# A graph layer with nucleus attention: the level of each selection from sums over the sorted candidates

### Which function is being tuned?

```python
# N = 3327 rows, 256 wide; run for STEPS = 2
def _top_p_attention(X, W1, W2, W3):
    logits = (X @ W1.T @ W2.T) @ (X @ W3.T).T
    probs = softmax(logits, axis=-1)
    idx = argsort(-probs, axis=-1)
    sp = take_along_axis(probs, idx, axis=-1)
    keep_sorted = cumsum(sp, axis=-1) - sp < 0.9          # TOP_P
    A = probs * mask(keep_sorted)
    return A / maximum(A.sum(-1, keepdims=True), 1e-12)

R = (S + I) / rowsum                                      # S: 3327 x 3327
for n in range(STEPS):
    A = _top_p_attention(Xa, W1, W2, W3)
    Xf = R @ Xf
    Xa = A @ Xa
    Z = Z + Xf @ U1[n].T + Xa @ U2[n].T
h = layernorm(X + Z)                                      # then a mixture of 8 experts, top 2
```

### What does the change do?

In step 0 the window holds 40 candidates and not 32. The level `v`, the mass kept and the clipping value are worked out from three sums over the sorted window, straight after it, and they are put in tiles of their own (`lev`, `sinv`). What the loop alone needs (`digest`, the brackets `hiF`, `loF`, the state `st`) leaves the common path: its starting values are written by GpSimd (`brackets`, and four copies in `aim`, which now writes the aimed level straight into `tF`), and `digest` and the old `level` run only inside the loop. The loop itself is moved behind `sums` and `last_probe`, and in step 1 `nv`, which ScalarE's `steep` waits for, is written as soon as the level is known. Inside the loop of step 1 a pass over the tile on VectorE makes M again.

```diff
-WIN0 = 32
+WIN0 = 40
...
+                def brackets(s, i):
+
+                    p = i % 2
+                    pool.memset(st[:, p, 0:1], TOP)
+                    pool.memset(st[:, p, 1:3], 0.0)
+                    pool.memset(st[:, p, 3:4], 1.0)
+                    if s == 0:
+                        total = S[:, i % 4:i % 4 + 1]
+                        pool.memset(tF[:, p, 0:1], TOP)
+                        pool.memset(tF[:, p, 1:2], 0.0)
+                        pool.memset(hiF[:, p, 0:1], TOP)
+                        pool.memset(hiF[:, p, 1:2], 0.0)
+                        pool.tensor_scalar(loF[:, p, 0:1], total, (1 - TOP_P) * 0.9 / NP, None, ALU.mult)
+                        pool.tensor_scalar(loF[:, p, 1:2], total, 0.95, None, ALU.mult).then_inc(b_ok, 1)
...
                     fresh()
+                    pool.wait_ge(a_ok, T + i - 1)
+                    brackets(1, i)
...
+                    pool.tensor_copy(hiF[:, p, 0:1].bitcast(I32), hi[:, 0:1])
+                    pool.tensor_copy(hiF[:, p, 1:2], hi[:, 1:2])
+                    pool.tensor_copy(loF[:, p, 0:1].bitcast(I32), lo[:, 0:1])
+                    pool.tensor_copy(loF[:, p, 1:2], lo[:, 1:2])
...
-                    pool.tensor_copy(aimed[:, p:p + 1].bitcast(I32), q(4)).then_inc(g_ok, 1)
-
+                    pool.tensor_copy(tF[:, p, 0:1].bitcast(I32), q(4)).then_inc(g_ok, 1)
+
+                for i in range(T):
+                    reach(pool, a_ok, i - 1)
+                    pool.wait_ge(e_ok, i + 1)
+                    brackets(0, i)
...
-                def window(C, W, TT, Fh):
-
-                    link(dve.tensor_reduce(c(1), C[:, G8 - 1:NC8:G8], AX.X, ALU.max))
+                def candidates(e, p):
+
+                    link(dve.scalar_tensor_tensor(M[:, :], e, tF[:, p, 0:1], e, ALU.is_lt, ALU.mult, accum_out=c(6)))
+                    for t in range(NP // CW):
+                        last = dve.max(CE[:, p, t * G8:(t + 1) * G8], M[:, t * CW:(t + 1) * CW])
+                    link(last)
+
+                def window(p, W, TT, Fh):
+
+                    C, v = CE[:, p, :], lev[:, p, 0:1]
+                    dve.tensor_reduce(c(1), C[:, G8 - 1:NC8:G8], AX.X, ALU.max)
                     for r in range(W // G8):
                         link(dve.max(U[:, r * G8:(r + 1) * G8], C))
                         if r < W // G8 - 1:
                             link(dve.match_replace(C, U[:, r * G8:(r + 1) * G8], C, 0.0))
+                    dve.tensor_tensor(c(3), U[:, W - 1:W], c(1), ALU.max)
                     link(dve.tensor_tensor_scan(cum[:, 0:W], ones[:, 0:W], U[:, 0:W], Fh, ALU.mult, ALU.add))
-                    link(dve.scalar_tensor_tensor(wv[:, 0:W], cum[:, 0:W], TT, U[:, 0:W], ALU.is_ge, ALU.mult))
-                    dve.tensor_reduce(c(2), wv[:, 0:W], AX.X, ALU.max)
-                    link(dve.tensor_tensor(c(3), U[:, W - 1:W], c(1), ALU.max))
-                    dve.tensor_tensor(new[:, 3:4], c(2), c(3), ALU.is_le)
-                    link(dve.tensor_tensor(new[:, 0:1], c(2), c(3), ALU.max))
-                    link(dve.scalar_tensor_tensor(wv[:, 0:W], U[:, 0:W], new[:, 0:1], U[:, 0:W], ALU.is_gt, ALU.mult,
-                                                  accum_out=c(4)))
-                    link(dve.scalar_tensor_tensor(wv[:, 0:W], U[:, 0:W], new[:, 0:1], U[:, 0:W], ALU.is_ge, ALU.mult,
+                    link(dve.scalar_tensor_tensor(wv[:, 0, 0:W], cum[:, 0:W], TT, U[:, 0:W], ALU.is_ge, ALU.mult))
+                    link(dve.tensor_reduce(v, wv[:, 0, 0:W], AX.X, ALU.max))
+
+                def digest(p, W, TT, Fh):
+
+                    v, t, state = lev[:, p, 0:1], tF[:, p, :], st[:, p, :]
+                    dve.tensor_tensor(new[:, 3:4], v, c(3), ALU.is_le)
+                    link(dve.tensor_tensor(new[:, 0:1], v, c(3), ALU.max))
+                    dve.scalar_tensor_tensor(wv[:, 1, 0:W], U[:, 0:W], new[:, 0:1], U[:, 0:W], ALU.is_gt, ALU.mult,
+                                             accum_out=c(4))
+                    link(dve.scalar_tensor_tensor(wv[:, 2, 0:W], U[:, 0:W], new[:, 0:1], U[:, 0:W], ALU.is_ge, ALU.mult,
                                                   accum_out=c(5)))
                     link(dve.tensor_scalar(new[:, 1:3], sm[:, 4:6], Fh, None, ALU.add))
-
...
-                def any_row(x):
-
-                    link(dve.tensor_scalar(fl[:, 0:1], x, 0.0, None, ALU.is_gt))
...
+                def any_row():
+
                     link(dve.transpose(flT[:, :], fl[:, :]))
...
                 def select(s, i):
 
                     p, e, total, TT = i % 2, e_of(s, i), S[:, i % 4:i % 4 + 1], c(0)
+                    v, W, Fh = lev[:, p, 0:1], WIN if s else WIN0, tF[:, p, 1:2]
                     fresh()
                     dve.wait_ge(e_ok, s * T + i + 1)
-                    dve.tensor_scalar(loF[:, 0:1], total, (1 - TOP_P) * 0.9 / NP, None, ALU.mult)
-                    dve.tensor_scalar(loF[:, 1:2], total, 0.95, None, ALU.mult)
                     link(dve.tensor_scalar(TT, total, TOP_P, None, ALU.mult))
                     if s == 0:
-                        window(CE[:, p, :], WIN0, TT, zer[:, 0:1])
-                        dve.tensor_copy(hiF[:, 0:1], new[:, 0:1])
-                        dve.tensor_copy(hiF[:, 1:2], new[:, 2:3])
-                        link(dve.tensor_copy(st[:, :], new[:, :]))
+                        dve.wait_ge(b_ok, i + 1)
+                        window(p, W, TT, Fh)
+                        link(dve.tensor_tensor(fl[:, 0:1], v, c(3), ALU.is_le))
                     else:
                         dve.wait_ge(g_ok, i + 1)
-                        dve.tensor_copy(tF[:, 0:1], aimed[:, p:p + 1])
-                        dve.memset(hiF[:, 0:1], TOP)
-                        dve.memset(hiF[:, 1:2], 0.0)
-                        dve.memset(st[:, 0:1], TOP)
-                        dve.memset(st[:, 1:3], 0.0)
-                        link(dve.memset(st[:, 3:4], 1.0))
-                        below(e, p, total, TT)
-                    any_row(st[:, 3:4])
-
+                        candidates(e, p)
+                        link(dve.tensor_tensor(Fh, total, c(6), ALU.subtract))
+                        window(p, W, TT, Fh)
+                        dve.tensor_scalar(nv[:, p:p + 1], v, -STEEP, None, ALU.mult).then_inc(v_ok, 1)
+                        link(dve.tensor_tensor(c(8), Fh, TT, ALU.is_ge))
+                        link(dve.tensor_scalar(fl[:, 0:1], v, c(3), c(8), ALU.is_le, ALU.max))
+                    any_row()
+                    dve.scalar_tensor_tensor(wv[:, 1, 0:W], cum[:, 0:W], TT, U[:, 0:W], ALU.is_lt, ALU.mult, accum_out=c(4))
+                    dve.scalar_tensor_tensor(wv[:, 2, 0:W], U[:, 0:W], v, U[:, 0:W], ALU.is_gt, ALU.mult, accum_out=c(5))
+                    link(dve.scalar_tensor_tensor(wv[:, 3, 0:W], U[:, 0:W], v, ones[:, 0:W], ALU.is_equal, ALU.mult,
+                                                  accum_out=c(9)))
+                    dve.tensor_scalar(c(10), c(4), v, Fh, ALU.add, ALU.add)
+                    dve.tensor_tensor(c(11), c(4), c(5), ALU.subtract)
+                    link(dve.tensor_scalar(c(9), c(9), 1.0, None, ALU.max))
+                    dve.reciprocal(c(9), c(9))
+                    link(dve.scalar_tensor_tensor(c(10), total, 1e-12, c(10), ALU.mult, ALU.max))
+                    dve.tensor_scalar(lev[:, p, 1:2], c(11), v, c(9), ALU.add, ALU.mult)
+                    link(dve.reciprocal(sinv[:, p:p + 1], c(10)))
+
+                def search(s, i):
+
+                    p, e, total, TT = i % 2, e_of(s, i), S[:, i % 4:i % 4 + 1], c(0)
+                    W, Fh, t, hi, lo = WIN if s else WIN0, tF[:, p, 1:2], tF[:, p, :], hiF[:, p, :], loF[:, p, :]
                     with dve.While(still):
                         fresh()
+                        if s == 1:
+                            dve.wait_ge(m_ok, i + 1)
+                        link(dve.tensor_scalar(TT, total, TOP_P, None, ALU.mult))
+                        digest(p, W, TT, Fh)
                         for _ in range(HALVINGS):
-                            link(dve.tensor_scalar(c(6), hiF[:, 0:1].bitcast(I32), 0.5, None, ALU.mult))
-                            link(dve.scalar_tensor_tensor(tF[:, 0:1].bitcast(I32), loF[:, 0:1].bitcast(I32), 0.5,
...
+                        candidates(e, p)
+                        link(dve.tensor_tensor(Fh, total, c(6), ALU.subtract))
+                        window(p, W, TT, Fh)
+                        digest(p, W, TT, Fh)
+                        link(dve.tensor_scalar(fl[:, 0:1], st[:, p, 3:4], 0.0, None, ALU.is_gt))
+                        any_row()
+                        level(s, i)
+                        if s == 1:
+                            link(dve.tensor_scalar(M[:, 0:N], e[:, 0:N], lev[:, p, 0:1], STEEP, ALU.subtract, ALU.mult))
                     fresh()
...
-                    dve.tensor_scalar(c(7), c(4), v, c(6), ALU.mult, ALU.mult)
```

(87 more changed lines are left out.)

### What does the profiler show before the change?

How to read it: one execution, slowest core, us unless ns; L and a number is a source line. 1 busy time by engine, 2 the same in 40 slices (tenths; PEclk the granted TensorE clock), 3 DMA queues, 4 the chain that set the end, 5 groups by cost and what they waited for, 6 DMA issues and landing times. The chain is left out here.

```text
span 2621.2 us, 32476 instructions
## 1 busy us (share of the span) xinstructions
PE 2064.2 (79%) x9702; PEld 1575.0 (60%) x9702; DVE 1745.1 (67%) x6051; ACT 1077.8 (41%) x1493; POOL 699.3 (27%) x1872
## 2 busy tenths in 40 slices
PE   5899977999997798689898999999843232249996
PEld 4677756777775586467766776667632222226554
DVE  4666676666667652688988899888988847213332
ACT  4333322333332224666777667776742001012211
POOL 0000000000000001556655566556643000443333
PEclk9999988999999899799999999999966665569998
DMA  3111111111111112111111111111000063223332
GB/s 111 40 57 57 57 42 44 57 57 57 57 57 42 44 57 88 47 49 55 48 61 61 47 46 61 61 48 54 25 5 9 4 222 139 75 77 60 58 56 36
DMA packets 64347, 152.64 MB, mean 58 GB/s; under 512 B 7105, under 2 KB 48513, under 8 KB 63617
## 3 DMA queue, kind: packets, MB, share of 16 engines
q1 hardware_dynamic: 53136, 135.58, 16.1%
q0 software_dynamic: 10992, 14.61, 3.3%
HBM read 123.36 MB, written 26.81 MB: 57 GB/s over the span
## 5 line engine op out<-in xcount | busy, mean ns | idle before, releaser
L472 PE MATMUL bank<-Xf,adj 128*128 128x257 f32 x1352 | 360.9, 401 | 0.0
L472 PE MATMUL bank<-X,adj 128*128 128x257 f32 x1352 | 349.1, 387 | 0.0
L440 PE MATMUL bank<-Xa,AT 128*128 128x256 f32 x1352 | 326.0, 384 | 7.1 <-ACT AT L542 7.1
L440 PE MATMUL bank<-X,AT 128*128 128x256 f32 x1352 | 326.9, 383 | 0.0
L533 ACT COPY L<-bank 128x512 f32<-128x512 f32 (+1 forms) x416 | 189.6, 509 | 323.1 <-PE bank L489 322.9
L472 PEld LDWEIGHTS bank<-Xf,adj 128*128 128x128 f32 x1352 | 256.6, 197 | 100.0 <-issue 64.5
L542 ACT ACTIVATE AT<-bank 128x512 f32<-128x512 f32 (+1 forms) x364 | 195.9, 568 | 270.7 <-PE bank L428 269.5
L472 PEld LDWEIGHTS bank<-X,adj 128*128 128x128 f32 x1352 | 246.7, 190 | 90.3 <-issue 56.9
L428 PE MATMUL bank<-ident,E 128*128 128x128 f32 x1040 | 161.4, 284 | 154.0 <-DVE E L810 140.8
L344 POOL TENSOR_SCALAR pm<-S 128x1 f32<-128x1 f32 x26 | 7.2, 277 | 1031.3 <-ACT E L564 1023.5
L440 PEld LDWEIGHTS bank<-Xa,AT 128*128 128x128 f32 x1352 | 250.1, 193 | 37.6 <-ACT AT L542 8.2
(11 more groups left out here) (341 smaller groups left out, 3683.2 us busy)
## 6 DMA issues: line engine op xcount, KB each, us to landing
adj<-in_adjT SPq DMA_DIRECT2D x104, 832.0 KB, 4.5
xgs<-xg SPq DMA_DIRECT2D x59, 129.0 KB, 2.0
h_dram<-hb SPq DMA_DIRECT2D x52, 128.0 KB, 2.0
W1e<-in_W1e SPq DMA_DIRECT2D x1, 4096.0 KB, 22.2
W2e<-in_W2e SPq DMA_DIRECT2D x1, 4096.0 KB, 31.5
Xf<-in_x SPq DMA_DIRECT2D x1, 3328.0 KB, 12.4
hx<-h_dram SPq DMA_DIRECT2D x26, 128.0 KB, 2.2
xs<-h_dram SPq DMA_DIRECT2D x1, 3328.0 KB, 12.8
```

The lines of the kernel that those rows point to most:

```text
L440: last = pe.matmul(psA[:, 0:D], AT[:, n % NAT, y, :], (Xa1[:, jt, :] if s else X0[:, jt, 0:D]), start=(jt == 0), stop=(jt == T - 1))
L472: last = pe.matmul(psR[n % 2][:, 0:D + 1], adj[:, j // HALF, j % HALF, :], (X0 if n < T else Xf1)[:, j, :], start=(j == 0), stop=(j == T - 1))
```

### How fast was the old version?

| | before |
|---|---|
| median of 3 runs (lowest to highest) | 2626.08 us (2623.1 to 2628.55) |
| the profiled execution, its own time | 2623.28 us |
| its span in the trace | 2621.2 us |
| PE busy, whole span | 2064.2 us (79%) |
| DVE busy, whole span | 1745.1 us (67%) |
| ACT busy, whole span | 1077.8 us (41%) |
| POOL busy, whole span | 699.3 us (27%) |

### What was expected?

The prediction took TensorE to pace step 0 and VectorE step 1, with TensorE the limit there after the change. Gains of 70 us (loops), 46 us (step 1) and 5 us (last tiles) made 121 us: 2505 us, range 2465 to 2565.

### What happened to the run time?

New time over old: 0.9704, so faster.

| | before | after |
|---|---|---|
| median (lowest to highest) | 2627.32 us (2623.1 to 2628.66) | 2548.91 us (2548.21 to 2549.71) |
| ratio, 95% interval | | 0.9704 (0.9688 to 0.9721) |
| span of the profiled run | 2621.2 us | 2546.5 us |
| DVE busy, whole span | 1745.1 us | 1590.2 us |
| POOL busy, whole span | 699.3 us | 812.0 us |

A forecast was written before the change was run, and what follows sets the result against it.

The forecast's parts named there:

- Both loops of step 0 would go: Step 0: 40 candidates close both tiles left open at 32, chance 0.7; both loops go, saving about 70 us.
- What a loop costs: Step 0: each loop stops TensorE some 32 us, plus 3 us for its clock; one that stays runs some 4 us longer.
- TensorE's clock: Step 0, around a loop: clock granted at 0.81 costs at most 11 us more, of which 3 us were taken.
- Step 1: 2 us a tile, 46 us in all: Step 1: VectorE's tile loses about 4.5 us net, TensorE becomes the limit; 2 us per tile over 23 tiles, 46 us.
- nv sent out early: Step 1: nv goes out right after the level, ahead of 7 us of bookkeeping, flag and loop branch; ScalarE's steep waits for it.
- GpSimd's aim 1 us later: Step 1: GpSimd's aim comes about 1 us later, a cost allowed for in the 2 us gained per tile.
- The last tiles, 5 us: Last tiles, with no diffusion beside them: 4.5 us gained each, less about 4 us per loop left there, 5 us net.

### Why the prediction came out high on the gain

The forecast was 2505 us (2465 to 2565), faster; measured were 2548.91 us. The gain was forecast at 121 us and is 78.4 us, 74.7 us between the two profiled spans. There step 0's loops gave 31.1 us of the 70 forecast and the steady tiles of step 1 27.5 of 46; the last tiles gave 2.2 us more than forecast, and 9.0 us came in stretches for which nothing was forecast.

**Main cause of the measured time.** Two things give most of it. One of the two loops that VectorE ran in step 0, each over a tile with a row left open, is gone: with the 40 candidates alone in the kernel before, the time fell by 31 us (2591.91 us, ratio 0.9877). And VectorE, which set the pace of step 1, has less to do in each tile: the time of a tile, from one `keep` to the next, went from 36.89 to 35.76 us, 27.5 us over the steady tiles. With 6.55 us of small copies put back on VectorE, all else as changed, it went to 37.94 us, TensorE waited 2.2 us a tile for the kept tile, and the kernel took 2624.64 us (ratio to before 1.0004; that the two times meet is chance, as one loop of step 0 is still gone there and each tile of step 1 is longer than before).

**Both loops of step 0 would go: the step that failed.** The forecast took a row that stays open to need more than 32 candidates, and gave 0.7 that 40 close both tiles. One tile closed, and one did not: TensorE still waited 36.1 us there. 48 candidates left it open as well. With the bound from the eighth largest of each column group left out in step 0, the loop went and the time fell to 2512.06 us. The loop's condition has two parts, the last of the window and that bound; the forecast weighed only the first, though the code has both on one line.

**What a loop costs.** Forecast 35 us for each, about 4 us more for one that stays. Right: 34.1 us came back where the loop went, and the one that stayed holds TensorE 36.1 us, 31.9 before. From the level to the loop's first halving pass VectorE takes 8.5 us there, 4.3 before: the new sums come first, and `digest` is now done inside the loop. The forecast put 3 us of the 35 down to TensorE's clock, from a mean of 0.81 granted around a loop; the loop that went gave back 2.2 us more than the 31.9 us that TensorE had waited for it.

**Step 1: 2 us a tile, 46 us in all.** The mechanism was right and the size off: 1.13 us a tile and 27.5 us. Of these, 21 tiles at 1.13 us make 23.7; the rest comes mainly from four tiles of before that took 37.2 to 39.0 us. VectorE's tile without its waits on others went from 36.89 - 0.56 = 36.3 us to 35.76 - 2.35 - 2.94 - 0.27 = 30.2 us, 6.1 us less and not the 4.5 that were forecast; 1.2 us of it is the idle time at the loop's condition before nv, which vanishes with the loop moved behind `last_probe`. So VectorE hands the pace to TensorE, as foreseen. But TensorE has 33.2 us of work and still waits 2.5 us a tile for ScalarE's evictions (1.5 for logits, 1.0 for the transposed tile), 3.4 us before. The forecast let 1.3 us of those waits stay (36.9 - 2.0 - 33.6, where 712.28 of 780 gives 33.7 and not 33.6); 2.5 stayed. The other 5.0 us of VectorE's 6.1 became its own waits. Whether ScalarE's passes between its evictions are what keeps those 2.5 us stays open.

**nv sent out early.** The forecast named nv, the value that ScalarE's pass `steep` waits for, beside VectorE's shorter tile as a source of the gain. By itself it isn't one: with nv early and VectorE's tile long the tile took 37.94 us. And with nv written behind the sums, 3.6 us later, the time of the changed kernel is the same (2549.85 us), since ScalarE reaches steep only 6.9 us after nv. Another 3.3 us later, as far behind its level as before, where ScalarE waited 1.05 us a tile for it, it was not run.

**GpSimd's aim 1 us later.** Named as a cost; `aim` is the GpSimd work that gives VectorE the level to start from. It is hidden: after the change VectorE waits for TensorE first and never for the aim. Once VectorE sets the pace again it shows, as 1.47 us a tile in the kernel with the copies put back, 0.56 us before.

**The last tiles, 5 us.** Measured 7.2 us over the last four. Another 4.4 us came at the start and 3.9 us between the steps, which the forecast left out.

### What carries over to other kernels?

When a loop runs because of a condition with several parts, find which part holds it before one of them is widened: here one open tile yielded to a wider window, and the other, worth 37 us, not to one of 48 but to the other bound. When two engines are nearly level, a shorter tile on the one that sets the pace is worth only the distance to the next: of 6.1 us taken from VectorE, 1.13 us were gained. Work given to an engine with slack can still cost, if it closes the gaps in which a third engine gets through: with the pass that makes M moved from ScalarE to VectorE, the kernel took 2592.28 us, 43 us more.

### What did the hardware show that I had not expected?

GpSimd's small operations wait for some of VectorE's long passes. In the changed kernel one such line over 128x1 elements is on average 2878 ns long; its shortest, middle and longest operation in ns:

```profile
L374 POOL TENSOR_SCALAR pm<-tG,pm x78: 281/3659/3722, 998.2 to 1952.0; 128x1 f32<-128x1 f32 x78
```

One that meets no such pass takes about 0.3 us; those that start with VectorE's 3.68 us passes over two inputs take 3.6 to 3.7 us. While VectorE reduces the logits (3.62 us) or finds the eights (16 operations in 4.52 us), GpSimd goes on at 0.2 to 0.4 us each. With the pass that makes M moved to VectorE, a one-input pass of 1.94 us, one operation took 1.97 us, and three passes without a gap between them made a chain of three small operations last 9.5 us; the tile in which TensorE waited behind it took 40.0 us. The Trainium skill, "SBUF — State Buffer", section "Who interferes with whom", says that the port pair that GpSimd shares with VectorE is an exclusive lock: a VectorE instruction with two SBUF inputs contends with a GpSimd instruction that reads SBUF, a `tensor_scalar` in a two-port mode also takes it, and a `tensor_reduce` doesn't. These traces agree, by the numbers just given.

TensorE's granted clock was 1.00 over the 18 steady tiles of step 1 after, the upper of its two levels throughout, and on average 0.98 over 18 such tiles before. That isn't the source of step 1's gain: tiles of before with a clock of 1.00 took 36.9 us too. There, two tiles with 0.96 and 0.95 took 38.60 and 37.48 us, but others with 0.96 took 36.8 to 36.9, so it isn't shown that the clock lengthened them. In the loop of step 0 that stayed, the clock was 0.50, the lower level, from 380 us, after TensorE had fallen idle at about 373 us; it was still 0.50 in the first 2 us of work, from 408.89 to 411 us, and 1.00 again from 415 us. The means of 0.79 after and 0.81 before around that loop come mostly from time in which TensorE stood still.
